# Operator transfers issued at other tiles, and products of the identity on TensorE ahead of its waits

### What is the reference?

```python
x = LN(x + selective_ssm(x))        # convolution of 4 taps, projection, scan over 1024 steps, 16 states
x = LN(x + moe(x))                  # 8 experts 256 -> 1024 -> 256 with ReLU, the top 2 of a softmax per row
x = LN(x + fft_conv(x, krylov(A)))  # 64 companion matrices of 64 x 64; kernel of length 1024 for each 4 channels
x = LN(x + fp4_ffn(x))              # 256 -> 704 (gate and up, SiLU) -> 256, inputs and weights rounded in blocks of 16
```

### What was edited?

It moves the issues of the operator transfers to other tiles `t` of the transfer loop. It adds products of the 128 x 128 identity with itself on TensorE, into PSUM banks from which nothing reads them, in nine places, and moves two waits for `y1_read` ahead of such products.

```diff
--- before.py
+++ after.py
@@ -398,30 +398,32 @@
                 if t == 12:
                     sp.wait_ge(s("v_step"), half)
                     store_w(0).then_inc(s("w_stored0"), 16)
-                if t == 20:
+                if t == 18:
                     sp.wait_ge(s("v_step"), 2 * half)
                     store_w(half).then_inc(s("w_stored1"), 16)
+                if t == 21:
                     sp.dma_start(v_rows[0], vw[0:NK, half:P, 1:]).then_inc(s("v_stored0"), 16)
+                if t == 23:
                     sp.wait_ge(s("kk_done"), P // 8)
                     sp.dma_start(k_rows[:, P:2 * P], kk[NK:P, :]).then_inc(s("k_stored"), 16)
                     sp.dma_start(o_rows[:, KD:KD + P], kk[0:NK, :]).then_inc(s("k_stored"), 16)
-                if t == 24:
+                if t == 25:
                     sp.wait_ge(s("p1_stored"), 16)
                     sp.wait_ge(s("k_stored"), 16 * 4)
                     sp.wait_ge(s("v_stored0"), 16)
-                if 24 <= t < 40 and t % 4 == 0:
-                    turn_direct((t - 24) // 4)
-                if 26 <= t < 42 and t % 4 == 2:
-                    load_direct((t - 26) // 4)
-                if t in (25, 29):
-                    load_out(0, (t - 25) * 4)
-                if t in (33, 37):
-                    load_out(1, (t - 33) * 4)
+                if t in (25, 34, 38, 42):
+                    turn_direct((25, 34, 38, 42).index(t))
+                if t in (27, 36, 40, 44):
+                    load_direct((27, 36, 40, 44).index(t))
+                if t in (28, 35, 41, 45):
+                    i = (28, 35, 41, 45).index(t)
+                    load_out(i // 2, i % 2 * (PAIRS // 2))
+                if t in (29, 39, 43, 46):
+                    i = (29, 39, 43, 46).index(t)
+                    load_carry(0, i // 2, i % 2 * (PAIRS // 2))
                 if t == 31:
                     sp.wait_ge(s("v_step"), 4 * half)
                     sp.dma_start(v_rows[1], vw[0:NK, half:P, 1:]).then_inc(s("v_stored1"), 16)
-                if 41 <= t < 45:
-                    load_carry(0, (t - 41) // 2, (t - 41) % 2 * (PAIRS // 2))
                 if t == 50:
                     sp.wait_ge(s("v_step"), 8 * half)
                     sp.dma_start(v_rows[2], vw[0:NK, half:P, 1:]).then_inc(s("v_stored2"), 16)
@@ -923,6 +925,10 @@
                 pe.sem_inc(s(name), 1)
             pe.wait_ge(s("ident_ready"), 1)
 
+            def stay_busy(n, to):
+                for _ in range(n):
+                    nc.tensor.matmul(to[:, 0:P], ident[:, :], ident[:, :], start=True, stop=True)
+
             def x_turned(u):
                 h, b = u // B, u % B
                 pe.wait_ge(s(f"x_in{2 * b + h}"), 16)
@@ -1025,6 +1031,7 @@
                 nc.tensor.matmul(bank(6 + h), woG, scanC[:, 512 * h:512 * h + 512], start=False, stop=True,
                                  skip_group_check=True).then_inc(s("logits_y"), 1)
 
+            stay_busy(24, bank(1))
             pe.wait_ge(s("woG_ready"), 1)
             pe.wait_ge(s("rows_in"), 3 * 6)
             pe.wait_ge(s("scanC_ready"), 1)
@@ -1035,8 +1042,12 @@
             project(7)
             pe.wait_ge(s("rows_in"), 3 * 7)
             out_rows(2)
+            pe.wait_ge(s("y1_read"), 2)
+            stay_busy(10, out_bank(3))
             pe.wait_ge(s("rows_in"), 3 * 8)
             out_rows(3)
+            pe.wait_ge(s("y1_read"), 3)
+            stay_busy(10, out_bank(4))
             pe.wait_ge(s("scanC_ready"), 2)
             out_rows(4)
             logits_scan(1)
@@ -1048,14 +1059,16 @@
             last.then_inc(s("logits_done"), 1)
 
 
+            pe.wait_ge(s("y1_read"), TB)
+            stay_busy(38, bank(5))
             pe.wait_ge(s("x1_psum"), TB)
-            pe.wait_ge(s("y1_read"), TB)
             pe.wait_ge(s("picked"), 1)
             sums = r_exc.rearrange("p (e t) -> p t e", e=E)
             nc.tensor.matmul(bank(1)[:, 0:E], r_ones, sums[:, NT - 1, :], start=True, stop=True).then_inc(s("ranks_done"), 1)
             nc.tensor.matmul(bank(0)[:, 0:NT * E], before, r_M, start=True, stop=False)
             nc.tensor.matmul(bank(0)[:, 0:NT * E].rearrange("p (t e) -> p t e", e=E), r_ones, sums, start=False, stop=True).then_inc(s("ranks_done"), 1)
 
+            stay_busy(16, bank(5))
             for g in range(UNITS // HG):
                 mine = g % LO_ACT == LO_ACT - 1
                 if mine:
@@ -1105,6 +1118,7 @@
             def expert(t):
                 return pe.value_load(tile_expert[0:1, bass.ds(t, 1)], min_val=0, max_val=E - 1)
 
+            stay_busy(20, bank(5))
             pe.wait_ge(s("table_ready"), 1)
             x_rows(0, 0, 1)
             up(0, 0, 16, first=True)
@@ -1213,6 +1227,8 @@
             pe.wait_ge(s("operators_in"), 16 * (BATCHES + 4 + 4 * SHIFTS))
             pe.wait_ge(s("xgT_ready"), SLOT_TILES + 1)
             pe.wait_ge(s("wqT_ready"), n)
+            pe.wait_ge(s("x2_ready"), NT // 8)
+            stay_busy(22, bank(7))
             pe.wait_ge(s("x2_ready"), NT // 4)
             pe.wait_ge(s("x2_ready_too"), 5)
             enter(0)
@@ -1307,13 +1323,16 @@
                 if behind:
                     down_q(i - 1, 1 - k)
 
+            stay_busy(32, bank(1))
             pe.wait_ge(s("wqT_ready"), n)
             pe.wait_ge(s("conv_read"), 4 * BATCHES + 1)
             qx_cols(0, 0)
             gate_up(0, 0)
             qx_cols(1, 1)
-            for i in range(4):
-                tile(i, i % 2, behind=i > 0)
+            tile(0, 0, behind=False)
+            stay_busy(14, bank(5))
+            for i in range(1, 4):
+                tile(i, i % 2)
             with pe.Fori(4, NT - 3, 2) as i2:
                 for k in range(2):
                     tile(i2 + k, k)
```

### What did one profiled run look like?

One profiled execution on the slowest core, in us unless ns is written; L12 is line 12 of the kernel. 1 busy time (PEld: TensorE's weight loads), 2 busy tenths in 40 slices (PEclk: granted clock), 3 DMA queues, 4 the chain that ended last, 5 costly groups with the idle time before them and its releaser, 6 DMA issues.

```text
span 1045.4 us, 21401 instructions
## 1 busy us (share of the span) xinstructions
PE 934.8 (89%) x5858; PEld 775.6 (74%) x5859; DVE 627.8 (60%) x1819; ACT 426.5 (41%) x1144; POOL 470.7 (45%) x623
## 2 busy tenths in 40 slices
PE   6574699999889989999999999639689999999996
PEld 4121689999889989999999999539556666666664
DVE  6977724555535445454114545351588899999985
ACT  7754634434333434443444434363223333333322
POOL 1022034434333334443344343240258888888873
PEclk9866799999989999999999999969899999999999
DMA  5059746585778999766887765460000000000000
GB/s 178 7 187 360 225 159 188 167 239 170 189 218 271 281 262 284 208 197 200 225 260 212 212 200 152 114 146 3 1 1 14 17 15 15 15 15 15 15 15 25
DMA packets 126027, 148.33 MB, mean 142 GB/s; under 512 B 52561, under 2 KB 104605, under 8 KB 125345
## 3 DMA queue, kind: packets, MB, share of 16 engines
q1 hardware_dynamic: 111288, 128.67, 38.9%
q0 software_dynamic: 13680, 19.05, 9.4%
q10 hardware_dynamic: 1016, 0.14, 0.1%
HBM read 120.19 MB, written 31.84 MB: 145 GB/s over the span
## 4 chain that ended last, share of the span: by engine, by line
PE 79%; DVE 9%; DMA 4%; ACT 2%; SPq 2%; issue 2%; POOL 1%; ACTq 0%; DVEq 0%; POOLq 0%
PE bank L1091 23%; PE bank L1101 21%; PE bank L1256 14%; PE bank L1294 8%; DMA W<-in_L_ffn_w 3%; PE bank L1268 2%; DVE W L1352 2%; PE bank L1070 2%; PE bank L1200 1%; PE bank L1189 1%; PE bank L1120 1%; DVE stats L1447 1%; SPq L404 1%; PE bank L1179 1%; PE bank L1208 1%
## 5 line engine op out<-in xcount | busy, mean ns | idle before, releaser
L1091 PEld LDWEIGHTS bank<-X,W 128*128 128x128 f32 x2272 | 269.9, 195 | 17.1 <-issue 12.7
L1091 PE MATMUL bank<-X,W 128*128 128x128 f32 x2272 | 271.1, 279 | 11.8 <-DMA W<-in_L_ffn_w 10.7
L1101 PE MATMUL bank<-W,X 128*128 x1136 | 257.0, 379 | 0.7 <-DVE X L1587 0.7
L530 POOL DMA_INDIRECT x_rows<-X,scatter_ids x71 | 114.5, 1612 | 265.3 <-DMA x_rows<-X,scatter_ids 102.6
L1101 PEld LDWEIGHTS bank<-W,X 128*128 128x128 f32 x1136 | 210.3, 190 | 26.8 <-issue 1.1
L791 ACT ACTIVATE X<-bank,b1T 128x128 f32<-128x128 f32 x568 | 161.7, 368 | 101.9 <-PE bank L1091 101.0
L1587 DVE TENSOR_TENSOR X<-bank,X 128x256 f32<-128x256 f32 x71 | 30.1, 424 | 274.3 <-PE bank L1101 261.0
L1256 PE MATMUL bank<-W 128*128 128x352 f32 x512 | 160.0, 466 | 0.9 <-ACT W L852 0.9
L1576 DVE SCALAR_TENSOR_TENSOR W<-kac,W 128x64 f32<-128x64 f32 x511 | 146.1, 286 | 16.5
L1256 PEld LDWEIGHTS bank<-W 128*128 128x128 f32 x512 | 96.4, 193 | 50.4 <-issue 2.5
L804 ACT ACTIVATE X<-X 128x256 f32<-128x256 f32 x71 | 36.1, 509 | 210.8 <-DVE X L1587 210.8
(11 more groups left out here) (249 smaller groups left out, 1090.3 us busy)
## 6 DMA issues: line engine op xcount, KB each, us to landing
W<-in_L_ffn_w SPq DMA_DIRECT2D x79, 1024.0 KB, 12.0
x_rows<-X SPq DMA_DIRECT2D x16, 512.0 KB, 8.4
X<-in_L_attn_x SPq DMA_DIRECT2D x8, 512.0 KB, 8.8
t_rows<-k_rows SPq DMA_DIRECT2D x4, 1024.0 KB, 10.0
R<-t_rows SPq DMA_DIRECT2D x4, 1024.0 KB
X<-x_rows SPq DMA_DIRECT2D x8, 512.0 KB, 7.6
out<-X SPq DMA_DIRECT2D x32, 128.0 KB, 1.7
v_rows<-W SPq DMA_DIRECT2D x3, 1024.0 KB, 12.5
```

Of the source, the lines that this page charges most:

```text
L530: pool.indirect_dma_start(out=x2_rows, in_=y_out[k], in_offset=None, compute_op=ALU.add, out_offset=bass.IndirectOffsetOnAxis(ap=scatter_i ...
L1091: last = nc.tensor.matmul(bank(2 + 2 * k + hb)[:, P * q:P * q + P], w1_cur[k][:, kt, (4 * hb + q) * P:(4 * hb + q + 1) * P], xgT[k][:, kt, ...
L1101: last = nc.tensor.matmul(bank(6)[:, 0:D], hT[k][:, q, :], W2[:, bass.ds(e * (HT * D) + q * D, D)], start=(q == 0), stop=(q == HT - 1))
```

### How long did it take before?

| | before |
|---|---|
| median of 3 runs | 1044.29 us (1044.19 to 1046.8) |
| the profiled execution: its own time, its span | 1047.55 us, 1045.4 us |
| TensorE (PE) busy, mean granted clock | 934.8 us (89%), 0.947 |
| VectorE, ScalarE, GpSimd busy | 627.8, 426.5, 470.7 us |
| chain that ended last, by engine | PE 79%, DVE 9%, DMA 4% |
| expert weight loads | 79 issues of 1024 KB, median 12.0 us to landing |
| granted clock in 100 to 120, 680 to 700, 740 to 760 us | 0.62, 0.53, 0.74 |
| granted clock in 280 to 300, 380 to 400 us | 0.83, 0.91 |
| granted clock in most other stretches of 20 us from 140 us on | 1.00 |

### What was expected?

From about 132 to 662 us the expert stage, and in it TensorE, sets the end. Gains of 13 (transfers), 2.5 and 3.5 (clock) less 1 us for added products sum to 18, so 1026 us, range 1015 to 1036.

### What happened to the run time?

Change in run time: -1.5%.

The changed kernel takes 1028.29 us (median of 6 runs, 1025.69 to 1039.98) against 1045.32 us for the kernel before in the same job. The ratio is 0.985, with a 95% interval of 0.9801 to 0.9898: 1.0 to 2.0% faster. Its profiled execution took 1026.3 us, with a span of 1024.1 us, 21.3 us shorter than the span of before. The medians differ by 17.0 us: the execution profiled before was 2.2 us slower than its median, and the one profiled after 2.0 us faster, so the 21.3 us are more than the gain.

The account below looks back on a forecast made before the run.

Parts of the forecast that it names:

- The first term: Transfer loop, tile 20: four operator transfers issued together idle TensorE 7.28 us, then slow clock on 32 products; 9.7 us together.
- The second term: Transfer loop, behind the transfers of tiles 31 and 32: 3.04 us stop plus 1.89 us slow clock, 4.9 us together.
- forecast to give 13 us back: Expert stage: spreading the bundle and freeing tiles 32 and 33 recovers 13 of the 14.6 us lost at two stops.
- The risk: Tiles 38 to 46 each carry an operator transfer; nine late weight loads of 4.9 us would give about 1070 us; slower 0.04.
- The term for the clock: Identity products keep TensorE's clock up: 2.5 us, plus 3.5 us at other places, minus up to 1 us on the path.
- the 38, the 22 and the 32: Identity products ahead of routing ranks, operator stage and last stage: little gain expected, as they seemed to end too early.
- the 24 products: First stage, across an idle 6.94 us: keeping the clock up gains about 2.5 us over the next group and its followers.
- those ahead of the one-hot products and of the first expert tile: These end closer to their waits; with products inside the last stage, estimated to gain 3 to 4 us together.
- the rule of the prediction: Identity products at waits: little gain where they end 3 us or more early, since idle 3.04 us already cost the clock.

### Why was the prediction right?

Forecast were 1026 us, from 1015 to 1036; measured 1028.29 us. The main cause of the gain is the bundle of four operator transfers that was issued at once behind an expert weight load: with the bundle alone put back into the changed kernel, the time rose by 8.3 us to 1036.6 us, and TensorE stood idle for 8.88 us. The rest is the clock, 5.9 us with the products of the identity alone, and up to some 5 us, not all clear of noise, from the order of the later transfers.

The first term, 9.7 us for the stop behind the bundle, held: 8.3 us by the medians, 9.2 us against a kernel without the bundle, timed beside it. The mechanism was as said, the queue that was held, with one correction: the transfer that was seen holding the queue for 10.23 us is not slow by itself. Behind a weight load alone it is issued in 0.54 us; it held the queue 9.25 to 10.23 us in the three traces in which another store of 1 MB stood right ahead of it.

The second term, 4.9 us for a stop behind the transfers of tiles 31 and 32, was read from one execution as if it were in all. A kernel with that stretch unchanged and only the products added shows no such stop, and one with all later transfers at their old tiles was 4.7 us slower without it. The size was about right, the form was not, and the cause is not settled. It was not a held queue like the first: the chain of before shows the weight load in question issued right behind the products that it waits for, done at 369.90 us, and late in landing.

```profile
370.06 13.56 DMA W<-in_L_ffn_w
```

The load behind the bundle, issued at 286.15 us, landed after 4.88 us. The expert stage was forecast to give 13 us back; its trace gave 14.9, and the moved transfers alone won 10.8 us by the medians.

The risk, that a transfer behind each of the tiles 38 to 46 would make nine weight loads late, did not come: the changed kernel has no idle time behind any weight load.

The term for the clock, 2.5 + 3.5 - 1 = 5 us, came out as 5.9 us with the products alone, but by two errors that offset each other. The step that failed is "where the products end 3 us or more before the wait does, I expect little; the 38, the 22 and the 32 look like that". The prediction gives no lengths for these groups, but it calls the x32 of an expert tile 32 products where the program issues 16; so it likely took a record of the profile for a product, and the groups for half as long as they are. The trace shows two records for each float32 product: the 32 products ahead of the last stage took 7.41 us, 0.23 us each, and ended 1.21 us before the wait; the 22 ahead of the operator stage ended as it began. With these two groups and the 38 taken out, the first products of these stages took 3.25 us instead of 1.75 and 7.51 instead of 5.00, and the stages behind the expert tiles 5.0 us more. The 38 did give little.

The Trainium skill, page "FP8 and Floating Point Precision", section "TensorE Precision Notes", says that a true float32 product takes four passes through the array. An estimate from that page, 4 x 128 columns at 2.4 GHz, is 0.21 us; this trace agrees, with 0.23 us.

The other error lies in the first stage, where the 24 products were to give 2.5 us and those ahead of the one-hot products and of the first expert tile more; the stage won 1.4 us in all. The clock was not what failed there. In the profiled execution the 24 ended 3.02 us before the wait and the stretch to the next group of its kind fell from 7.66 to 6.34 us; in five other kernels with the same 24 products they ended 0 to 1.4 us before it, and the stretch took 4.69 us, 3.0 less than before. Here the kernel with the products alone, timeline of TensorE:

```profile
52.88 1.13 PE L1024 MATMUL bank<-V_first,R 64*128 64x512 f32 x4
53.94 1.13 PE L1025 MATMUL bank<-X,ident 128*128 128x512 f32 x2
```

The routing table that the one-hot products make was ready at 124.09 us instead of 127.03. Half of these 2.9 us was lost behind it, where GpSimd gathers the rows of the first expert tile; before and after, timeline of GpSimd:

```profile
128.30 1.25 POOL L519 DMA_INDIRECT X<-x_rows,gather_ids  x1 [1.01 <-POOL gather_ids L516]
126.86 1.41 POOL L521 DMA_INDIRECT X<-x_rows,gather_ids  x1 [2.51 <-issue]
```

GpSimd stands idle for 2.51 us ahead of the gather instead of 1.01, and for 3.4 to 3.9 us in four other kernels with all the products; the profile names nothing that it waits for, and the cause stays open. The 20 products ahead of the first expert tile ended 2.30 us before their wait, and the first expert products took 5.46 us against 5.33 before. So the rule of the prediction, that products help where they last until near the end of a wait, was sound; two groups had been put on the wrong side of it, and in the first stage the path behind the products was left out. That the sum came out is luck in this term.

### What carries over to other kernels?

Read a queue's own timeline before a transfer is called slow: an issue that takes 0.5 us alone can hold an in-order queue for 10 us behind another one, and what suffers is the next load behind it. Spread large transfers between the loads that the busiest engine waits for; here one to a tile went in without a stop.

Work that nothing reads can hold TensorE's clock across a wait, but only if it lasts until shortly before the wait ends: here it helped in full with up to 1.4 us left, and in part or not at all with 2.2 to 3.0 us left. Then follow the path behind it: products that made a table ready 2.9 us earlier gave 1.4 us, because the wait of another engine behind it grew. Count the length of such work from a group of known products, not from records.

One profile is one execution. A stop that stands in it once may not be in the next, so a term that rests on it deserves a smaller weight than one with a cause in the order of the program. The bundle's stop stood in all three traces of kernels that had the bundle, the other stop in one of the two that had the whole old order.

### What did the runs show of the hardware?

The clock fell late. In the changed kernel TensorE idled 3.02 us ahead of 51.7 us, and the clock was still at 2.4 GHz in the first group behind; it fell while the engine was already at work again (windows view: 0.50 is 1.2 GHz):

```profile
48.00:51.00 3.00, 0.70 (x7) 0.51 (x5) 2.86 (x5) 0.00 (x0) 0.00 (x0) 1.00 0.00 0
51.00:53.00 2.00, 1.28 (x5) 0.54 (x6) 1.97 (x4) 0.00 (x0) 0.00 (x0) 0.93 0.00 0
53.00:56.00 3.00, 3.00 (x4) 1.25 (x5) 2.96 (x5) 0.00 (x0) 0.00 (x0) 0.50 0.00 0
```

The same first expert products, in four kernels: 3.84 us after 0.97 us of idle time, 5.46 us after 2.30 us, 6.20 us after 3.42 us, and 5.33 us after 5.03 us without products ahead. The gap of one microsecond was free; those of 2.30 and 3.42 us cost as much as the one of five, or more.
